# A four-layer transformer stack on one core: the fourth attention's keys and values made during the first two layers, its steps in one loop

## The diff under test

The 16 key pieces (8 heads x 2 halves) and 16 value pieces (two of the four-head halves x 8 batches, now with tokens on partitions, so that no transposes follow) are made by a counter-driven helper `kv_pe`: 24 of them at fixed places in the first two layers, the last 8 (values of heads 4 to 7) before and after the layer norm of the fourth attention. ScalarE copies each from PSUM to a small SBUF buffer and SyncE stores it in device memory; in the fourth attention, SyncE loads keys and values back per head. The rotary turn of the keys stays in the fourth attention. There, TensorE now goes through 66 rounds of one loop without a break at a head: scores of step n, transposes of n-1, the query piece of n+5, values product of n-1, output projection of n-2. The rotary tables are made in quarters of 256 tokens, the context is split into halves earlier, and six small VectorE operations of the second attention (`band`) move from the first router to behind its statistics.

```diff
+    wk3 = [tiles(i["L3_xattn_Wk"][:, h * P:(h + 1) * P]) for h in range(8)]
+    wv3 = i["L3_xattn_Wv"].reshape(KT, P, 2, 512).transpose(2, 0, 1, 3)
+    units = [tiles(lora(i["L0_ffn_A"]).T)] + wk3[:2] + [i["L0_ffn_B"].transpose(0, 2, 1).reshape(P, D)] + wk3[2:]
+    units += [wv3[0, k] for k in range(KT)]
     wb = i["L1_ffn_W_base"].T
...
+        raw_k = nc.dram_tensor("raw_k", (8, P, TOK), F32).ap()
+        raw_v = nc.dram_tensor("raw_v", (2, B, P, 512), F32).ap()
...
+        def kv_pe(t, upto):
+
+            while next_kv[0] < upto:
+                i = next_kv[0]
+                next_kv[0] += 1
+                u = unit_kv(i)
+                if i == 0:
+                    t.wait_ge(c_lo, KT)
+                if i >= 2:
+                    t.wait_ge(c_ev, i - 1)
+                o = bank_kv(i)[:]
+                if i < 16:
+                    t.wait_ge(w_lo, u + 1)
+                    uh, ul = slot(u)
+                    c = slice(i % 2 * HALF, (i % 2 + 1) * HALF)
+                    for k in range(KT):
+                        kc = slice(k * P, (k + 1) * P)
+                        ins = mm3(o, uh[:, kc], ul[:, kc], cTh[:, k, c], cTl[:, k, c], k == 0, k == KT - 1)
+                else:
+                    c = slice((i - 16) % 8 * P, ((i - 16) % 8 + 1) * P)
+                    for k in range(KT):
+                        t.wait_ge(w_lo, u + k + 1)
+                        uh, ul = slot(u + k)
+                        ins = mm3(o, cTh[:, k, c], cTl[:, k, c], uh, ul, k == 0, k == KT - 1)
+                ins.then_inc(c_pj, 1)
+                if i < 16 and i % 2:
+                    owed[0] += 1
+                if i in (23, 31):
+                    owed[0] += 4
...
+            def between(b):
+
+                if b == 3 and i == 1:
+                    kv_pe(t, 21)
+                if b == 5:
+                    router_logits_pe(t, i, 0, th, tl)
+
...
+            if i == 1:
+                kv_pe(t, 20)
+            ln_pe(t, n_ln, between)
             router_logits_pe(t, i, 1, th, tl)
+            if i == 1:
+                t.wait_ge(c_ev, 21)
...
+        def kv_act(a, upto):
+
+            while done_kv[0] < upto:
+                i = done_kv[0]
+                a.wait_ge(c_pj, i + 1)
+                if i >= 2:
+                    a.wait_ge(*free_kv(i - 2))
+                nc.scalar.activation(kvs[:, i % 2, :], bank_kv(i)[:], ACT.Copy).then_inc(c_ev, 1)
+                done_kv[0] += 1
+
...
+            for i in range(24):
+                load.upto(unit_kv(i) + (10 if i >= 18 else 5))
+                store_kv(i)
             load.upto(U_L3X)
...
+            def keys_load(h, half):
+
+                if h:
+                    sp.wait_ge(a3_rp, rope_k(h - 1, half))
+                nc.sync.dma_start(kraw[:, half, :], raw_k[h, :, half * HALF:(half + 1) * HALF]).then_inc(s_k3[half], 16)
+
+            def values_load(h, half):
+
+                if h:
+                    sp.wait_ge(a3_pv, B * (h - 1) + 4 * half + 4)
+                nc.sync.dma_start(v3[:, 4 * half:4 * half + 4, :],
+                                  raw_v[h // 4, 4 * half:4 * half + 4, :, h % 4 * P:(h % 4 + 1) * P].rearrange("b j e -> j b e")
+                                  ).then_inc(s_v3[half], 16)
+
+            sp.wait_ge(*free_kv(22))
+            sp.wait_ge(*free_kv(23))
+            for half in range(2):
+                keys_load(0, half)
+                values_load(0, half)
+            for i in range(24, N_KV):
+                store_kv(i)
+            sp.wait_ge(*free_kv(N_KV - 2))
+            sp.wait_ge(*free_kv(N_KV - 1))
+            load.upto(U_L3X + 8)
+            for h in range(8):
+                load.upto(U_L3X + 8 * h + 12)
+                if h < 7:
+                    keys_load(h + 1, 0)
+                    keys_load(h + 1, 1)
+                    values_load(h + 1, 0)
+                load.upto(U_L3X + 8 * h + 16)
+                if h < 7:
+                    values_load(h + 1, 1)
 
             if XD_L3F:
                 sp.wait_ge(x_done, XD_L3F)
...
+            for n in range(64):
+                h, b = n // B, n % B
+                if b == 2:
+                    lo.upto(U_L3X + 8 * h + 8)
+                if n + 4 < 64:
+                    query_sum(n + 4)
+                g.wait_ge(a3_rc, n + 1)
+                pb = probs[:, n % 3, :].rearrange("p (r j) -> p r j", r=4)
+                nc.gpsimd.tensor_tensor(pb, pb, rsums[:, n % 4, :].unsqueeze(2).to_broadcast((P, 4, P)),
+                                        ALU.mult).then_inc(a3_pn, 1)
+                if 2 <= b <= 6:
+                    lo.upto(min(U_L3X + 8 * h + (9, 11, 12, 13, 14)[b - 2], N_UNITS))
+                if b == 1 and h:
+                    key_sum(h, 1)
+                if b == 5 and h < 7:
+                    key_sum(h + 1, 0)
...
+            for n in range(65):
+                h, b = n // B, n % B
+                if n:
+                    m = n - 1
+                    a.wait_ge(a3_t, m + 1)
+                    if m >= 3:
+                        a.wait_ge(a3_pv, m - 2)
+                    nc.scalar.activation(probsT[:, m % 3, :], bank[2][:], ACT.Copy).then_inc(a3_pt, 1)
+                if b == 2 and n < 64:
+                    hi.upto(U_L3X + 8 * h + 8)
+                if n < 64:
+                    a.wait_ge(a3_mx, n + 1)
+                    if n >= 3:
+                        a.wait_ge(a3_t, n - 2)
+                    for r in range(4):
+                        c = slice(r * P, (r + 1) * P)
+                        ins = nc.scalar.activation(probs[:, n % 3, c], bank[n % 2][:, c], ACT.Exp,
+                                                   bias=nbias[:, n % 4, r:r + 1], scale=-1.0,
+                                                   accum_out=psums[:, n % 4, r:r + 1])
+                    ins.then_inc(a3_e, 1)
+                    if 2 <= b <= 6:
+                        hi.upto(min(U_L3X + 8 * h + (9, 11, 12, 13, 14)[b - 2], N_UNITS))
+                if n:
+                    a.wait_ge(a3_pv, m + 1)
+                    if m >= 2:
+                        a.wait_ge(a3_y, m - 1)
+                    nc.scalar.activation(o3h[:, m % 2, :], bank[3 + m % 2][:], ACT.Copy).then_inc(a3_oh, 1)
...
+            for n in range(67):
+                h, b = n // B, n % B
+                if n >= 3:
+                    m = n - 3
+                    v.wait_ge(a3_y, m + 1)
+                    if m >= B:
+                        v.wait_ge(x_done, XD_L3X + m - B + 1)
+                    nc.vector.tensor_tensor(X[:, m % B, :], X[:, m % B, :], bank[5][:], ALU.add).then_inc(x_done, 1)
+                    if m >= 56:
+                        ln_step(v, LN_L3F[0], m - 56)
+                if n < 64:
+                    v.wait_ge(a3_s, n + 1)
+                    if n >= 4:
+                        v.wait_ge(a3_e, n - 3)
+                    s4 = by_tile(bank[n % 2][:])
+                    link(v, v_chain, nc.vector.copy_predicated(s4, mask3[:, b, :].unsqueeze(1).to_broadcast((P, 4, P)),
+                                                               big[:, :].unsqueeze(1).to_broadcast((P, 4, P))))
+                    nc.vector.tensor_reduce(nbias[:, n % 4, :], s4, AX.X, ALU.min).then_inc(a3_mx, 1)
+                    if n + 4 < 64:
+                        rope_queries(n + 4)
+                    v.wait_ge(a3_e, n + 1)
+                    if n >= 4:
+                        v.wait_ge(a3_pn, n - 3)
+                    nc.vector.reciprocal(rsums[:, n % 4, :], psums[:, n % 4, :]).then_inc(a3_rc, 1)
+                if 1 <= n < 65:
+                    m = n - 1
+                    v.wait_ge(a3_oh, m + 1)
+                    nc.vector.tensor_tensor(o3l[:, m % 2, :], bank[3 + m % 2][:], f32(o3h[:, m % 2, :]), ALU.subtract).then_inc(a3_ol, 1)
+                if b == 1 and 0 < h < 8:
+                    rope_keys(h, 1)
+                if b == 5 and h < 7:
+                    rope_keys(h + 1, 0)
...
+            owed[0] += 1
+            kv_pe(t, 4)
             router_turn_pe(t, 0)
-            bh, bl = unit(U_L0F + 1)
+            bh, bl = unit(U_L0O)
+            t.wait_ge(c_ev, 4)
...
+                if b in (3, 5, 7):
+                    kv_pe(t, 6 + (b - 1) // 2)
...
+            tables_pe(1)
+            kv_pe(t, 10)
+            tables_pe(2)
+            kv_pe(t, 11)
+            tables_pe(3)
+            kv_pe(t, 12)
+            t.wait_ge(su_rc, 4)
...
+                if 1 <= b <= 5:
+                    kv_pe(t, 13 + b)
...
+            t.wait_ge(f_ev, 8)
+            kv_pe(t, 24)
+            owed[0] += 1
             router_turn_pe(t, 1)
...
-            def piece3(h, j):
-
-                half, r = ((j - 2) // 4, (j - 2) % 4) if 2 <= j < 10 else (j % 2, 0)
-                uh, ul = unit(U_L3X + 10 * h + (0 if j < 2 else 5 if j >= 10 else 1 + r))
-                th, tl = (xTh_b, xTl_b) if 2 <= j < 10 else (cTh, cTl)
-                if j >= 2:
```

(166 more changed lines are left out.)

339 lines of the change are left out of this document (123 added, 216 removed).

## What the kernel has to compute

```python
        nb, q_len, _ = query.shape
        q = (query @ Wq).reshape(nb, q_len, H, D).transpose(0, 2, 1, 3)
        k = (key @ Wk).reshape(nb, q_len, KVH, D).transpose(0, 2, 1, 3)
        v = (value @ Wv).reshape(nb, q_len, KVH, D).transpose(0, 2, 1, 3)
        cos_t, sin_t = _rope_tables(MAX_POS, D, ROPE_THETA)
        cos = cos_t[position_ids][:, None]
        sin = sin_t[position_ids][:, None]
        q = q * cos + _rotate_half(q) * sin
        k = k * cos + _rotate_half(k) * sin
        k = jnp.repeat(k, GROUPS, axis=1)
        v = jnp.repeat(v, GROUPS, axis=1)
        scores = jnp.einsum('bhqd,bhkd->bhqk', q, k) / jnp.sqrt(jnp.float32(D))
        mask = src_mask[:, None]
        scores = jnp.where(mask == 0, jnp.float32(-1000000000.0), scores)
        attn = jax.nn.softmax(scores, axis=-1)
        x = jnp.einsum('bhqk,bhkd->bhqd', attn, v)
        x = x.transpose(0, 2, 1, 3).reshape(nb, q_len, H * D)
        return x @ Wo
```

## Baseline

| what | value |
|---|---|
| median of 3 runs | 1780.62 us |
| the profiled execution's own time | 1777.81 us |
| its span in the trace | 1775.5 us |
| TensorE (PE) busy | 1519.6 us, 86% of the span |
| VectorE (DVE) busy | 958.6 us, 54% |
| GpSimd (POOL) busy | 544.4 us, 31% |
| ScalarE (ACT) busy | 540.6 us, 30% |
| PE's share of the chain that ended last | 62% |
| VectorE's share of that chain | 15% |
| mean granted TensorE clock | 0.945 of full speed |

### Profiler output for the unedited kernel

The page is one execution under the profiler, slowest core; times in us unless marked ns, Lnnn a source line. Parts: engine busy times, 40 slices in busy tenths (PEclk is TensorE's granted clock), DMA queues, the critical chain, the costliest instruction groups (busy, mean ns, idle before and its releaser), DMA issues.

```text
span 1775.5 us, 20141 instructions
## 1 busy us (share of the span) xinstructions
PE 1519.6 (86%) x6886; PEld 1071.1 (60%) x6886; DVE 958.6 (54%) x2158; ACT 540.6 (30%) x1410; POOL 544.4 (31%) x519
## 2 busy tenths in 40 slices
PE   0788888874659999989998789898999999999798
PEld 0444444343336877657876577676777777777555
DVE  2565666579663378842223555554545455555542
ACT  1223222231421245432211241515242323323332
POOL 5000000016032244231220554443434343534253
PEclk9999999997669899989999799999999999999899
DMA  4211111121010100001100111111010101100001
GB/s 146 54 30 30 42 37 24 36 89 30 1 66 18 30 1 25 13 24 48 48 12 28 50 48 36 31 30 37 24 37 24 36 24 36 37 24 7 6 1 48
DMA packets 48120, 60.73 MB, mean 34 GB/s; under 512 B 6114, under 2 KB 24802, under 8 KB 47892
## 3 DMA queue, kind: packets, MB, share of 16 engines
q1 hardware_dynamic: 47056, 58.21, 11.4%
q10 hardware_dynamic: 964, 1.25, 0.2%
HBM read 48.95 MB, written 2.10 MB: 29 GB/s over the span
## 4 chain that ended last, share of the span: by engine, by line
PE 62%; DVE 15%; POOL 6%; ACT 6%; issue 4%; SPq 3%; DMA 3%; POOLq 0%; DVEq 0%; ACTq 0%
PE bank L419 13%; PE bank L424 12%; PE bank L423 12%; SPq L816 3%; ACT probs L1232 3%; POOL ring_l L872 3%; PE bank L2107 3%; PE bank L1741 2%; DVE bank L1607 2%; PE bank L1730 2%; PE bank L1981 2%; DVE xn L1588 2%; DMA ring_l<-k 2%; DVE nbias L1609 2%; PE bank L1739 2%
## 5 line engine op out<-in xcount | busy, mean ns | idle before, releaser
L872 POOL TENSOR_TENSOR ring_l<-stage,ring_h 128x512 fp32r<-128x512 f32 x133 | 176.4, 1347 | 202.9 <-ACT ring_h L990 202.9
L419 PE MATMUL bank<-xTh_b,ring_h 128*128 128x512 f32 x464 | 185.1, 399 | 1.5 <-issue 1.5
L423 PE MATMUL bank<-xTl_b,ring_h 128*128 128x512 f32 x464 | 184.6, 398 | 0.0
L424 PE MATMUL bank<-xTh_b,ring_l 128*128 128x512 f32 x464 | 184.4, 398 | 0.0
L1232 ACT ACTIVATE probs<-bank,nbias 128x128 f32<-128x128 f32 x256 | 90.5, 365 | 296.7 <-DVE nbias L1609 296.7
L970 POOL TENSOR_TENSOR probs<-probs,rsums 128x512 f32<-128x512 f32 x64 | 78.4, 1225 | 192.6 <-DVE rsums L1601 192.6
L419 PE MATMUL bank<-ring_h,o3h 128*128 128x512 f32 x256 | 128.9, 503 | 0.8 <-issue 0.8
L963 POOL TENSOR_TENSOR q<-xn 128x512 f32<-128x512 f32 x64 | 86.1, 1351 | 83.0 <-DVE xn L1588 83.0
L990 ACT ACTIVATE ring_h<-stage 128x512 fp32r<-128x512 f32 x133 | 78.1, 630 | 106.4 <-PE bank L419 78.8
L1615 DVE TENSOR_TENSOR o3l<-bank,o3h 128x512 fp32r<-128x512 f32 x64 | 44.3, 692 | 113.5 <-ACT o3h L1245 113.3
L424 PE MATMUL bank<-ring_h,o3l 128*128 128x512 f32 x256 | 103.7, 405 | 0.0
(11 more groups left out here) (330 smaller groups left out, 3489.5 us busy)
## 6 DMA issues: line engine op xcount, KB each, us to landing
stage<-in_units_dram SPq DMA_DIRECT2D x133, 256.0 KB, 2.7
ring_h<-q SPq DMA_DIRECT2D x64, 64.0 KB, 2.0
ring_l<-k SPq DMA_DIRECT2D x64, 64.0 KB, 2.0
stage<-in_context_dram SPq DMA_DIRECT2D x8, 256.0 KB, 2.9
mask<-in_mask_row_dram SPq DMA_DIRECT2D x8, 256.0 KB, 3.2
out_dram<-X SPq DMA_DIRECT2D x8, 256.0 KB, 2.0
X<-in_x_dram ACTq DMA_DIRECT2D x1, 1024.0 KB, 5.7
X<-in_x_dram SPq DMA_DIRECT2D x1, 1024.0 KB, 9.2
```

The source lines that it names most:

```text
L419: ins = nc.tensor.matmul(out_ap, wh, mh, start=start, stop=False)
L423: nc.tensor.matmul(out_ap, wh, ml, start=False, stop=False)
L424: return nc.tensor.matmul(out_ap, wl, mh, start=False, stop=stop)
L872: nc.gpsimd.tensor_tensor(ring_l[:, place_of(u), :], stage[:, u % STAGE, :], f32(ring_h[:, place_of(u), :]), ALU.subtract).then_inc(w_lo, 1)
```

## Forecast, written ahead of the run

The prediction took TensorE to bound the fourth attention. From 1780.6 us it took 125 us off for what leaves that stage and added 15 and 25 us for work placed elsewhere: 1695 us, between 1660 and 1730.

## Measured

The edit saved 6.9% of the run time.

The changed kernel took 1655.22 us (median of 4 runs, 1653.29 to 1655.96) against 1779.93 us before (median of 4 runs, 1771.69 to 1781.76): a ratio of 0.9306, 95% interval 0.9276 to 0.9336, or 125 us less.

What follows compares the result with a forecast made beforehand.

Steps and rivals of the forecast that it cites:

- What the merged loop recovers: Fourth attention: a third of the 22.9 us wait for transposed probabilities, plus the clock dips, comes back: 20 us.
- The value transposes: Fourth attention: the value transposes with their wait leave the stage, about 15 us (7.5 plus 8.6 us in six heads).
- What the moved work is worth: Fourth attention: a piece of 12 matmuls costs 2.6 to 3.0 us; the 32 key and value pieces are worth 90 us.
- Eight value pieces around the norm: Layer norm before the fourth attention: 22 us of pieces, a third fitting into the norm's idle time: +15 us.
- The first layers: First two layers: 24 pieces, 65 us of TensorE, mostly fit under VectorE; held-up links and extra conversions cost +25 us.
- Loading keys and values back: Fourth attention: loading keys and values costs nothing visible, as DMA is 7 to 12% busy.
- The way to a slower kernel: Early pieces at half clock delay VectorE's chain (+110 us), merged loop stays at 10.4 us a step: near 1800 us; slower 0.03.

## Looking back

### Why the prediction was wrong

The main cause of the 125 us: TensorE bounds the fourth attention, the merged loop took the breaks between its eight heads away, and three quarters of the key and value work now stand in the first two layers, most of it in TensorE's idle time. Neither half does it alone. With the keys and values made early but the old head-by-head loop, the kernel took 1742.6 us; with the merged loop but all pieces late, directly before the attention, 1705.1 us; with both, 1655.2 us. The loop is worth 87 us on top of the early pieces, the early pieces 50 us on top of the loop.

**What the merged loop recovers: 20 us. Wrong, and this is the step that failed.** The prediction took a third of one wait (22.9 us before the values product, of which 20.1 stood behind the transposed probabilities) and the clock dips, and left 8.3 us a step. The loop runs at 7.75 us a step where nothing waits, TensorE busy 49.4 of 50 us, and at 7.9 on the mean. From the first scores to the end of the stage, 636.6 us became 503.9, or 132.7 us less. In that stretch stand 27 pieces fewer (30 key and value pieces are gone, three query pieces came in), 75.6 us at 2.8 each, and the value transposes with their waits are gone, 21.4 us. The rest, some 36 us, is the loop's: an estimate by difference, and nearly twice the 20. Once the pieces are gone from the rounds the loop is worth far more, the measured 87 us (1742.6 to 1655.2).

The error was to price the loop by the waits listed in the kernel before. Those are what was left after the value pieces had filled the gap at each head's start: with the pieces gone and the loop kept, the waits grew from about 43 to 77 us, and a head shrank by 7 us for 12 us of matmuls removed. What a merged loop removes is the fill and the drain of the pipeline at every head, with the half clock behind them, whatever covers them at the moment. Refilling two rounds of the old loop with query pieces gave 25 of the 87 us; spreading the rest over the other rounds gave none of the remaining 62 (1717.4 and 1723.0 us), though about 21 us of that last kernel's waits come from its own order of VectorE's work. So most of the rest is put down to the break itself (three rounds a head without scores, two without a values product); no run took the break alone away.

**The value transposes: 15 us. Too small.** The 7.5 us of transposes and 8.6 us of waits that the prediction added up belong to six of the eight heads. All 64 take 10.0 us at the same rate, and their waits were 11.4 us, so 21.4 us in all.

**What the moved work is worth: 2.6 to 3.0 us a piece. Right.** A piece is 12 matmuls 0.233 us apart, 2.8 us; putting 24 of them back before the attention lengthened the stage by 66.5 us. The Trainium skill, "TensorE: Matmul & The Clock Gate", section "Back-to-back issue gap", gives N / 2.4 + 2.5 ns for isolated matmuls, 216 ns at 512 columns, and about 131 ns for a sustained stream; the rows here show neither, and the measured 233 ns decides.

**Eight value pieces around the norm: +15 us. Right.** Three of the eight were nearly free: moved behind the norm they cost 7.5 us of their 8.4. They run while VectorE and ScalarE work on the norm, and keep TensorE's clock: 0.96 in the window at 1000 to 1010 us, 0.50 with the pieces gone from there. The other five stand behind the norm at 2.8 us each, 14 us.

**The start of the norm: nothing in the sum, some 9 us in the traces.** The stretch from the end of the block before to the first scores fell from 55.8 to 47.1 us, though ten pieces follow the norm in both kernels. In the kernel before, GpSimd made six low halves of weights ahead of the norm's factors (`rstd`), and the norm's first transposes stood 14.3 us behind the end of the block, which is at 971.89 us:

```profile
976.91 7.38 POOL L872 TENSOR_TENSOR ring_l<-stage,ring_h 128x512 fp32r<-128x512 f32 x6 [50.34 <-ACT ring_h L990]
...
986.15 2.10 PE L486 MATMUL bank<-ident,xn 128*128 128x128 f32 x8 [15.60 <-DVE xn L459]
```

In the changed kernel the factors come as the statistics do, the low halves follow behind the norm, and the first transposes stand 5.1 us behind the end of the block at 992.65 us:

```profile
984.85 0.54 POOL L458 TENSOR_TENSOR rstd<-vare,mhalf 128x1 f32<-128x1 f32 x1
...
997.74 1.11 PE L490 MATMUL bank<-ident,xn 128*128 128x128 f32 x8 [0.92 <-DVE xn L463]
```

With the three pieces moved behind the norm it is 5.2 us, so the pieces are not the reason. This is read from the traces; no run changed that order alone.

**The first layers: +25 us. Right in size (20.8), half right in its reason.** The 24 pieces cost 18 us of the 67 they contain: that much came back in the stages before the attention when they were taken out, and the kernel gained 8.4 us when they were cut to a quarter. But the second attention's 14 us, the largest single loss, hardly moved (83.7 to 81.1 us both times). With no early piece in it, what ended last there were the rotary tables, now made in quarters. TensorE's product with a quarter and GpSimd's one-hot matrix (`hot`) for the next take turns, as `hot` holds one quarter. TensorE in the kernel with all pieces late, then in the kernel before, from the first of these table products to the matmuls that read the band matrices (with VectorE's first operation behind the bands):

```profile
452.49 5.05 PE L2039 MATMUL bank<-hot,probsT 128*128 128x256 f32 x16
461.45 5.41 PE L2039 MATMUL bank<-hot,probsT 128*128 128x256 f32 x16 [3.90 <-POOL hot L1049]
470.62 6.30 PE L2039 MATMUL bank<-hot,probsT 128*128 128x256 f32 x16 [3.77 <-POOL hot L1049]
477.66 3.89 PE L2060 MATMUL bank<-rows,bands 128*128 128x32 f32 x24 [0.75 <-ACT sinT L1293]
...
468.89 0.45 DVE L1629 TENSOR_SCALAR rows<-rows 128x32 f32<-128x32 f32 x2
```

```profile
458.12 16.23 PE L1845 MATMUL bank<-hot,tabs 128*128 128x512 f32 x32
474.18 2.76 PE L1852 MATMUL bank<-rows,bands 128*128 128x32 f32 x24
```

That is 25.2 us against 16.1, 9 of the 11 us that stay. The six band matrices, which VectorE also makes in this stage now (11 us), were done at 468.9 us there, 8 us before TensorE read them; so they did not hold the stage up, and the router stage that lost them took 46.8 us in that kernel where it had been 53.2. This is read from the traces; no run moved the tables or the bands alone. The third attention's 5.7 us stand at its opening, where TensorE waited 5.9 us for the norm while ScalarE waited 7.7 us for weight loads. The same wait stands in the kernel with all pieces late (5.9 us), so the pieces are not its cause either.

**Loading keys and values back: free. Right.** The DMA share in the loop rose from 0.10 to 0.14, and none of TensorE's waits there ends on such a load.

**The way to a slower kernel** (early pieces delaying every link of the chain at half clock, and one wait a step through the single transpose bank) did not come: TensorE's clock in those layers rose, from 0.50 to 0.91 in the window at 440 to 460 us, and the transposes waited 6.0 us in all.

In sum: 90 + 15 + 20 - 15 - 25 us was forecast, which is 85. The fourth attention gave 141.5 us instead of 110. Of the 31.5 us between them about 16 are the loop's term, 9 the norm's start and 6 the transposes; the moved work came out as summed (66.5 and 7.5 us, against 90 less 15). The first layers cost 4 us less than forecast. Another 4 us lie in the measuring: the spans of the two traces differ by 121.3 us, the medians by 125, and the runs of the kernel before by up to 10.

### What to carry to other kernels

Where an inner loop is a software pipeline over engines, price its break from the timeline of a head's start and end, not by the waits that the trace lists: work that happens to stand in the gap hides them, and moving that work away turns them back into waits. Here the first transposes came 8.1 us behind the first scores of a head, and the whole break cost 12.7 us a head (75.7 against 63.0). The two halves of such a change don't add up: the moved work alone gave some 35 us, the merged loop alone 75, both together 125. Before adding work to a stage, look for a norm or a reduction that leaves TensorE idle: three pieces under a norm cost about 1 us of their 8.4 and kept the clock up. And look at what stands ahead of a norm on the engine that makes its factors: six weight conversions there went with 9 us of idle TensorE.

### What the runs showed of the hardware

VectorE's small operations depended on what GpSimd was doing. Before the change the first band matrices were made while GpSimd subtracted weight halves; the same operation (L588, 128 x 128) took 1.19 us then and 0.29 us ten microseconds later, when GpSimd compared integers. VectorE's rows and GpSimd's, kernel before:

```profile
404.24 1.19 DVE L588 TENSOR_SCALAR bands<-probs,conv 128x128 f32<-128x128 f32 x1
...
413.67 0.29 DVE L588 TENSOR_SCALAR bands<-probs,conv 128x128 f32<-128x128 f32 x1
```

```profile
398.77 10.35 POOL L872 TENSOR_TENSOR ring_l<-stage,ring_h 128x512 fp32r<-128x512 f32 x8 [10.67 <-ACT ring_h L990]
409.11 11.46 POOL L905 TENSOR_SCALAR hot<-pos_i,con 128x1024 f32<-128x1024 int32 x4
```

The band operations together took 20.8 us before and about 11 us in their new place. The Trainium skill, "SBUF — State Buffer", section "SBUF: two separate sides", says that the two engines share a port pair under an exclusive lock, held for a whole instruction, where VectorE's operation runs in a 2-port mode or has two SBUF inputs. The 1.19 us row, about as long as one GpSimd subtraction (10.35 us for eight), agrees with that. The 0.29 us row at 413.67 us does not show it: GpSimd ran four comparisons of 2.9 us each without a break around it, and VectorE was not held up in that row.

TensorE's granted clock followed its short breaks. At a head's start with 6.2 us of idle time it was 0.50, and the next scores took 1.91 us where 1.06 is usual. In the merged loop, with no wait over 3.6 us, the clock was 0.99 of full speed over 495 us, against 0.95 in the kernel with early pieces and the old loop.
